# A DLRM forward pass: six of thirteen gathers per block shortened, the rows left over fetched singly by SyncE's queue

**Profile.** The page is one execution under the profiler, slowest core; times in us unless marked ns, Lnnn a source line. Parts: engine busy times, 40 slices in busy tenths (PEclk is TensorE's granted clock), DMA queues, the critical chain, the costliest instruction groups (busy, mean ns, idle before and its releaser), DMA issues.

```text
span 538.1 us, 8632 instructions
## 1 busy us (share of the span) xinstructions
PE 395.5 (73%) x1888; PEld 314.8 (58%) x1888; DVE 286.8 (53%) x1459; ACT 324.8 (60%) x1621; POOL 394.1 (73%) x422
## 2 busy tenths in 40 slices
PE   2767668686777876778776787767867777696875
PEld 1656556574656665557654675546656665475755
DVE  2354755546474454655547464454754547555464
ACT  1464866647676565765647666465765647656484
POOL 6777777777777777777777777777777777777770
PEclk9975868566685756857577576765768556675656
DMA  3212121111211221222121212211112112111120
GB/s 111 53 52 54 54 56 51 53 54 54 52 51 54 54 53 50 54 54 53 49 54 54 53 49 54 54 54 49 53 54 54 50 52 54 54 51 51 54 55 1
DMA packets 13928, 28.44 MB, mean 53 GB/s; under 512 B 6863, under 2 KB 7120, under 8 KB 13905
## 3 DMA queue, kind: packets, MB, share of 16 engines
q0 software_dynamic: 13312, 27.29, 19.1%
q1 hardware_dynamic: 606, 1.04, 0.7%
HBM read 28.29 MB, written 0.01 MB: 53 GB/s over the span
## 4 chain that ended last, share of the span: by engine, by line
POOL 66%; issue 29%; PE 1%; ACT 1%; DMA 1%; POOLq 1%; DVE 0%
POOL gathered L200 66%; DMA gathered<-in_emb,rows 1%; ACT dots L224 1%; PE top_bank L417 1%; PE p_bank L403 0%; POOLq L206 0%; POOLq L70 0%; PE t_bank L384 0%; DVE dots L343 0%; DVE vecs L341 0%; POOLq L198 0%; POOLq L195 0%; PE top_bank L425 0%; PE top_bank L430 0%; DVE top L303 0%
## 5 line engine op out<-in xcount | busy, mean ns | idle before, releaser
L200 POOL DMA_INDIRECT gathered<-in_emb,rows x416 | 393.5, 946 | 128.6 <-issue 126.5
L316 DVE COPY dots<-p_bank 26x28 f32<-26x28 f32 (+3 forms) x1280 | 240.4, 188 | 139.5 <-PE p_bank L403 121.7
L224 ACT COPY dots<-p_bank 26x28 f32<-26x28 f32 (+3 forms) x1280 | 242.5, 189 | 62.8 <-PE p_bank L403 47.1
L384 PE MATMUL t_bank<-ident,gathered 128*128 128x128 f32 x416 | 150.2, 396 | 133.0 <-DMA gathered<-in_emb,rows 131.5
L403 PE MATMUL p_bank<-vecs 128*128 128x104 f32 x1024 | 193.4, 353 | 1.1 <-ACT vecs L216 1.1
L384 PEld LDWEIGHTS t_bank<-ident,gathered 128*128 128x128 f32 x416 | 74.1, 186 | 196.9 <-DMA gathered<-in_emb,rows 189.6
L403 PEld LDWEIGHTS p_bank<-vecs 128*128 128x128 f32 x1024 | 176.3, 261 | 10.3 <-issue 6.1
L216 ACT COPY vecs<-t_bank 128x494 f32<-128x494 f32 (+4 forms) x323 | 76.9, 303 | 142.2 <-PE t_bank L384 140.9
L417 PE MATMUL top_bank<-dots,tw_pair 128*128 128x128 f32 x224 | 49.5, 412 | 1.4 <-ACT dots L224 1.4
L417 PEld LDWEIGHTS top_bank<-dots,tw_pair 128*128 128x128 f32 x224 | 48.6, 326 | 1.7 <-DVE dots L316 1.7
L303 DVE TENSOR_SCALAR top<-top_bank,square_sb 128x128 f32<-128x128 f32 x16 | 5.6, 350 | 74.0 <-PE top_bank L417 74.0
(11 more groups left out here) (17 smaller groups left out, 31.8 us busy)
## 6 DMA issues: line engine op xcount, KB each, us to landing
gathered<-in_emb,rows POOLq DMA_INDIRECT x416, 2.5
tw_pair<-in_pair_weights SPq DMA_DIRECT2D x1, 448.0 KB, 4.4
square_sb<-in_square SPq DMA_DIRECT2D x1, 227.5 KB, 3.1
index_sb<-in_index SPq DMA_DIRECT2D x1, 195.0 KB, 3.1
first_sb<-in_first SPq DMA_DIRECT2D x1, 117.0 KB
index_sb<-in_index SPq DMA_DIRECT2D x1, 19.5 KB, 1.6
probabilities<-prob SPq DMA_DIRECT2D x1, 7.5 KB
probabilities<-prob SPq DMA_DIRECT2D x1, 0.5 KB
```

The costliest lines, as they stand in the source:

```text
L200: nc.gpsimd.indirect_dma_start(gathered[:, par, k, :], None, table, bass.IndirectOffsetOnAxis(rows[:, par, k:k + 1], 0)).then_inc(s_gather ...
L224: last = nc.scalar.copy(to, at)
L316: last = nc.vector.tensor_copy(to, at)
L384: last = nc.tensor.transpose(t_bank[c % 2][:, (k - k0) * P:(k - k0 + 1) * P], gathered[:, par, k, :], ident[:])
```

**Starting point.**

| what | value |
|---|---|
| time, median of 3 (lowest to highest) | 539.38 us (539.38 to 539.88) |
| profiled execution: its time, its span | 540.06 us, 538.1 us |
| TensorE (PE) busy | 395.5 us (73%) |
| VectorE (DVE) busy | 286.8 us (53%) |
| ScalarE (ACT) busy | 324.8 us (60%) |
| GpSimd (POOL) busy | 394.1 us (73%) |
| mean granted TensorE clock | 0.673 |

**Task.**

```python
B, NUM_SPARSE, VOCAB, EMB, DENSE_IN = 2048, 26, 12500, 128, 13   # 2048 samples are given
h = relu(dense_x @ bw1 + bb1)                     # 13 -> 256
x_bottom = relu(h @ bw2 + bb2)                    # 256 -> 128
sparse_embs = emb_tables[arange(26)[None, :], sparse_x]   # 2048 x 26 rows of 128 float32
combined = concatenate([x_bottom[:, None, :], sparse_embs], axis=1)      # 27 vectors a sample
interactions = einsum('bfd,bgd->bfg', combined, combined)
x_int = interactions[:, rows, cols]               # the 351 pairs above the diagonal
t = relu(concatenate([x_bottom, x_int], -1) @ tw1 + tb1)
t = relu(t @ tw2 + tb2)
return sigmoid(t @ tw3 + tb3)                     # 2048 x 1
```

**Change tried.** The first six gathers of a block take 127, 126, 125, 124, 122 and 120 rows, so 1 + 2 + 3 + 4 + 6 + 8 = 24 rows are left over, the last partitions of their tiles. Their raw indices and table bases come in as one more input on one partition; VectorE turns all 32 x 24 = 768 of them into byte addresses in four operations. SyncE then, for each block, waits like GpSimd for the half to be free, loads 24 addresses into registers and issues 24 DMAs of one row of 512 bytes. TensorE waits for all 24 ahead of a block's first transpose.

```diff
+ROW_BYTES = 4 * P
+TAKEN = (127, 126, 125, 124, 122, 120)
+REST = [(k, r) for k, n in enumerate(TAKEN) for r in range(n, P)]
...
             sp.dma_start(first_sb[:], first).then_inc(s_first, 16)
+            sp.dma_start(rest_sb[:], rest_index).then_inc(s_rest_in, 16)
             sp.dma_start(square_sb[:], square).then_inc(s_square, 16)
...
+            def rest_rows(b, par, reuse):
+
+                if reuse:
+                    sp.wait_ge(s_trans, NT * (b - 1))
+                    sp.nop(nofuse=True)
+                with ExitStack() as held:
+                    regs = [held.enter_context(sp.register(f"rest{par}_{reuse}_{k}")) for k in range(len(REST))]
+                    sp.load(regs, rest_at[:, bass.ds(b * len(REST), len(REST))])
+                    for reg, (k, r) in zip(regs, REST):
+                        at = sp.snap(reg, donate=True, min_val=0, max_val=(FIELDS * VOCAB - 1) * ROW_BYTES)
+                        sp.dma_start(gathered[r:r + 1, par, k, :].bitcast(U8),
+                                     table_bytes[bass.ds(at, ROW_BYTES)].rearrange("(a n) -> a n", a=1)
+                                     ).then_inc(s_rest[par], 16)
+
+            sp.wait_ge(s_rest_at, 1)
+            rest_rows(0, 0, False)
+            rest_rows(1, 1, False)
+            with sp.Fori(1, PAIRS) as i:
+                rest_rows(2 * i, 0, True)
+                rest_rows(2 * i + 1, 1, True)
...
                 for k in range(GATHERS):
+                    n = TAKEN[k] if k < len(TAKEN) else P
                     nc.gpsimd.indirect_dma_start(
-                        gathered[:, par, k, :], None, table,
-                        bass.IndirectOffsetOnAxis(rows[:, par, k:k + 1], 0)).then_inc(s_gather[par][k], 16)
+                        gathered[0:n, par, k, :], None, table,
+                        bass.IndirectOffsetOnAxis(rows[0:n, par, k:k + 1], 0)).then_inc(s_gather[par][k], 16)
...
+            def rest_addresses():
+
+                dve.wait_ge(s_rest_in, 16)
+                nc.vector.tensor_scalar(rest_wrap[:], rest_sb[:, 1, :], 0.0, float(VOCAB), ALU.is_lt,
+                                        ALU.mult).then_inc(s_rest_math, 1)
...
             table_rows(1, 1)
+            rest_addresses()
             dve.wait_ge(s_square, 16)
...
                 k0, k1 = chunks[c]
+                if c == 0:
+                    pe.wait_ge(s_rest[par], 16 * len(REST) * (turn + 1))
                 for k in range(k0, k1):
                     pe.wait_ge(s_gather[par][k], 16 * (turn + 1))
```

More of the change, by code:

```diff
@@ L8 @@
 U32 = mybir.dt.uint32
+U8 = mybir.dt.uint8
 ALU = mybir.AluOpType
@@ L17, with dlrm_kernel @@
 BANK = 512
-def dlrm_kernel(nc, index, first, square, pair_weights, emb, out):
+ROW_BYTES = 4 * P
+TAKEN = (127, 126, 125, 124, 122, 120)
+REST = [(k, r) for k, n in enumerate(TAKEN) for r in range(n, P)]
+def dlrm_kernel(nc, index, rest_index, first, square, pair_weights, emb, out):
     FIELDS, VOCAB, EMB = emb.shape
@@ L98, in dlrm_kernel @@
         tb3_sb = columns[0:1, KH + 4:KH + 5]
+        rest_sb = sb("rest_sb", [1, 2, BLOCKS * len(REST)], I32)
+        rest_wrap = sb("rest_wrap", [1, BLOCKS * len(REST)])
+        rest_clip = sb("rest_clip", [1, BLOCKS * len(REST)])
+        rest_byte = sb("rest_byte", [1, BLOCKS * len(REST)])
+        rest_at = sb("rest_at", [1, BLOCKS * len(REST)], I32)
         hidden = sb("hidden", [P, KH, PAIR])
@@ L135, in dlrm_kernel @@
         s_rows = sem("s_rows")
+        s_rest_in = sem("s_rest_in")
+        s_rest_math = sem("s_rest_math")
+        s_rest_at = sem("s_rest_at")
+        s_rest = [sem(f"s_rest{p}") for p in range(2)]
         s_gather = [[sem(f"s_gather{p}_{k}") for k in range(GATHERS)] for p in range(2)]
@@ L153, in dlrm_kernel @@
         out_row = out.rearrange("(a s) o -> a (s o)", a=1)
+        table_bytes = emb.rearrange("f v d -> (f v d)").bitcast(U8)
         HEAD = (1 + 2) * GATHERS
@@ L286, in table_rows @@
                                                in1=index_sb[:, 0:GATHERS], op0=ALU.max, op1=ALU.add).then_inc(s_rows, 1)
+            def rest_addresses():
+                dve.wait_ge(s_rest_in, 16)
+                nc.vector.tensor_scalar(rest_wrap[:], rest_sb[:, 1, :], 0.0, float(VOCAB), ALU.is_lt,
+                                        ALU.mult).then_inc(s_rest_math, 1)
+                dve.wait_ge(s_rest_math, 1)
+                nc.vector.scalar_tensor_tensor(out=rest_clip[:], in0=rest_sb[:, 1, :], scalar=float(VOCAB - 1),
+                                               in1=rest_wrap[:], op0=ALU.min, op1=ALU.add).then_inc(s_rest_math, 1)
+                dve.wait_ge(s_rest_math, 2)
+                nc.vector.tensor_scalar(rest_byte[:], rest_clip[:], 0.0, float(ROW_BYTES), ALU.max,
+                                        ALU.mult).then_inc(s_rest_math, 1)
+                dve.wait_ge(s_rest_math, 3)
+                nc.vector.tensor_tensor(out=rest_at[:], in0=rest_byte[:], in1=rest_sb[:, 0, :],
+                                        op=ALU.add).then_inc(s_rest_at, 1)
             def hidden_relu(i):
@@ L513 @@
             at += 1
+    tiles = np.asarray(r_sparse_x).reshape(samples * fields // per_block, per_block // P, P)
+    where = np.array([P * k + r for k, r in REST])
+    rest_index = np.stack([np.tile(where % fields * (vocab * ROW_BYTES), len(tiles)),
+                           np.stack([tiles[:, k, r] for k, r in REST], axis=1).reshape(-1)])
     ins = {
         "index": np.concatenate([base, np.asarray(r_sparse_x).reshape(samples * fields // P, P).T], axis=1),
+        "rest_index": rest_index.astype(np.int32)[None],
         "first": np.concatenate([np.asarray(r_dense_x).T, np.asarray(L0_rec_bw1)], axis=1),
```

**Effect.** The kernel now needs 18.4% more time.

The kernel takes 638.61 us (638.24 to 639.04) against 539.61 us, a ratio of 1.1835 with a 95% interval of 1.1814 to 1.1855: 99 us slower. The forecast was 537 us, with a range of 531 to 568.

A forecast was written before the change was run, and what follows sets the result against it. GpSimd's gathers and gaps were taken to bound the kernel; 24 fewer rows a block would save at most 5.7 us over 32 blocks, about half counted, 3 us, gaps unchanged, giving 537 us, range 531 to 568.

The forecast's parts named there:

- GpSimd sets the time, and TensorE has room: Whole kernel: GpSimd's 416 gathers and their gaps make 95% of the chain; TensorE waits 131.5 us for gathered data.
- Fewer rows, less preparation: GpSimd's gathers: 24 fewer rows a block save at most 7.4 ns each, 5.7 us in all; about half counted, 3 us.
- SyncE keeps up: SyncE's 24 single-row DMAs a block: at 0.46 us each, perhaps 13 to 15 us with loads and arithmetic, inside 16.3 us.
- The strongest way to the other side: SyncE's register-addressed DMAs cost 0.70 us each, a block 17.8 us; SyncE sets the pace, about 580 us; no separate chance.
- The weaker rival: GpSimd's six short gathers, not dividing evenly among DMA engines, might each take 0.1 us longer: 19 us; no separate chance.
- The chance of slower: Whole kernel: chance 0.40 of being slower by over 0.2%, against 0.45 faster and 0.15 within 0.2%.

**Why the prediction was wrong.**

The main cause of the 99 us: a gather is dealt out evenly over as many DMA engines as the largest divisor of its row count up to 16, and GpSimd, the engine that sets the time, takes about 13 ns longer to prepare it for each row that one engine gets. 128 rows are 8 on each of 16 engines and take 0.945 us; 127, a prime, all go to one and take 2.56 us; 126, 125, 124, 122 and 120 rows take 0.99, 1.21, 1.29, 1.67 and 0.98 us. The six cost 3.03 us more a block, and 32 blocks make 97 of the 99 us. With the same 24 rows left over from three gathers of 120 rows the kernel took 545.3 us, from one of 113 and one of 119 rows 592.0 us. The packets of GpSimd's queue show the same division: 28,160 against 13,312 before, exactly what this division gives (127 rows on one engine, 61 on each of two, and so on) with eight rows to a packet, if the engines without rows get as many packets as the others.

The Trainium skill, DMA: Bandwidth & Descriptors, section "Why a DMA increments its semaphore by 16 and not by 1", gives this rule for the number of engines and names 127 partitions as a case of one. These runs agree, by preparation times (127 rows 2.56 us, 128 rows 0.945 us), landing times (7.9 us against 2.5 us) and packet counts. The same section reports for trn2 that some direct copies from GpSimd use 16 engines, each with a sixteenth of the partitions, rounded up; the indirect ones here did not, as 127 rows would then have been 8 on an engine, like 128.

Step by step:

- **GpSimd sets the time, and TensorE has room.** Right. The chain of work that ended last has GpSimd's gathers and the gaps between them at 96%, and TensorE's new wait for the single rows was one of 12.9 us at the start, without effect on the end.
- **Fewer rows, less preparation: 7.4 ns a row as the most, half of it as the estimate, 3 us saved.** This is the step that failed, in size and in sign. In a run whose 13 gathers took 13 different row counts, all multiples of 16 had 16 engines at work, and going from 128 rows to 16 saved 0.945 - 0.86 = 0.085 us, 0.8 ns a row. Twenty-four rows at that price are 0.02 us a block and 0.6 us in the kernel. So about 0.85 us of the 0.945 us of a full gather is fixed, where I had counted on half, and next to nothing was to be had by taking a few rows off. The row counts chosen turned that into a loss of 97 us.
- **SyncE keeps up.** Right, and with more room than I gave it (13 to 15 us of work in a block of 16.3 us). I had taken 0.46 us for one of its DMAs from the large loads at the start; the single rows went out every 0.32 us, and SyncE waited 8.4 us a block, of 19.3 us now. The strongest way to the other side that I named, SyncE at 0.70 us a DMA and a kernel of 580 us, was therefore not the one that came. With 720 of the 768 single-row transfers left out the kernel still took 638.52 us against 638.61 us.
- **The weaker rival, that row counts which do not divide evenly take GpSimd longer to prepare.** This was the mechanism. I gave it 0.1 us a gather and 19 us in all; it measured 0.50 us on average, from 0.035 us (120 rows) to 1.61 us (127 rows), and 97 us in all. More than half of it comes from one of the six. The chance of slower, 0.40, rested more on SyncE setting the pace, which did not come, than on this rival, so that the kernel came out slower bears that chance out only in part. The range ended at 568 us, below even the 580 us that I named for SyncE.

The profile of the kernel before could not give the size: all its 416 gathers have 128 rows, and one row count shows neither a slope nor a step. What it left open needed a second row count before it was priced at 0.1 us.

**What to carry to other kernels.**

Give an indirect DMA a row count that is a multiple of 16 wherever it can be had, by padding or by fetching a few rows twice; if it must be something else, look at rows divided by the largest divisor up to 16, not at the rows. Padding was not tried here, but row counts of 16, 32, 64, 96, 112 and 128 all took between 0.86 and 0.945 us. The count of the queue's packets gives a badly divided gather away: 32 a gather with 128 rows, 272 with 127. Taking rows off a gather that already spreads over 16 engines saves its issuing engine next to nothing (0.085 us from 128 rows to 16). Each gather costs 0.86 us and a gap of 0.30 us even with 16 rows, so the thing to reduce is the number of gathers; that was not tried either. And where only one size of an operation stands in the profile, its split into a fixed part and a part by size is unknown: measure a second size before building on it.

**What the runs showed of the hardware that was not expected.**

- GpSimd's preparation of an indirect DMA of 512-byte rows over 16 engines takes 0.86 us for 16 rows and 0.945 us for 128, which is 12 ns for each further row on one engine. Over fewer engines it is 0.88 us and 13 ns for each further row on one engine, to 2.56 us for 127.
- The end of that busy time is not the end of the transfer: the gather of 127 rows was prepared in 2.56 us and landed 8.0 us after its issue. The Trainium skill, Perfetto Trace Analysis, section "DMA Instruction — SWDGE (GPSIMD)", says that the profiled end is the end of descriptor generation; the two numbers agree.
- A full gather right behind short ones is a little dearer too: 0.96 or 0.97 us behind one of 120 or 119 rows, against 0.945 us.
- SyncE's single-row DMAs with an address from a register took 0.225 us each and started 0.32 us apart, less than the 0.36 to 0.43 us of its large loads with fixed addresses.
- An engine that gets no rows of a gather is not left out of it. The packets of GpSimd's queue rose from 13,312 to 28,160 with the six short gathers, to 21,504 with one of 113 and one of 119, and stayed at 13,312 with three of 120. Counts, megabytes and packet sizes fit if every engine without rows gets 4 bytes for each row of the busiest one. That GpSimd's time goes by the busiest engine because it prepares as much for all 16 would fit this, but no run shows it apart.
